# Adding the output bias on VectorE during the copy out of PSUM, with the prologue and the end reordered

## The chip, the core and the metric

The kernel runs on one core of one Trainium2 chip. The metric is the device time of one execution in microseconds. TensorE (PE), VectorE (DVE), ScalarE (ACT), GpSimd (POOL) and SyncE (SP, which issues the DMAs) each have their own queue and work in order; they meet at semaphores.

## The reference, cut to what matters

Sixteen images of 128x128 pixels become 64 tokens each; 512 text tokens are appended; then comes one layer of linear attention over 8 heads with a decay, and a second part that, for these widths, adds the normalised value to itself once more.

```python
h = tok(x)                       # noisy linear, mish gate, W3, position code: 64 tokens
h = concatenate([h, txt])        # 576 tokens of 128 per batch entry
z = layernorm(h)
qkv = z @ qkv_w.T + qkv_b        # q, k through elu + 1; decay from z as well
num, den = causal sums of k*v and k, with decay, over the tokens so far
o = (num / den) @ out_w.T + out_b          # out_b is the output bias of this case
h = h + o * rsqrt(mean(o * o) + 1e-8) * norm_scale
h = h + layernorm(h)             # mean m and variance v: (h - m) / sqrt(v + 1e-5)
```

## The kernel before

The tokens are cut into chunks of 64. Two batch entries go side by side on the 128 partitions, and three chunks make a group: 8 pairs x 3 groups = 24 groups, numbered 0 to 23 (`LAST` is 23, `NEXT_LAST` 22). A software pipeline runs over `STEPS`, c = -2 to 23. In step c, TensorE does the scores, state and sums of group c (`cur`), the q, k, v and decay products of group n = c+1 (`new`), the output projection of group m = c-1 (`old`), and the transpose of the normalised input of a = c+2 (`ahead`). VectorE and GpSimd also finish group e = c-2 (scaling, residual) and f = c-3 (second layernorm and result). The order on every engine is written out by hand; the semaphores only hold it back.

The parts that the change touches:

- `project(g)` (L453): the product of the attention output `oT` with the output weights into `o_ps`, three 128x128 products (L460). Ahead of them a bf16 product of `ones_b` and `bias_o` (L457) puts the bias into `o_ps`. `bias_o` holds the bias as three bf16 parts in three rows, split by VectorE (`split_output_bias`, L747) and copied by ScalarE (`output_bias`, L579).
- ScalarE copies `o_ps` to `oc` (L638). `square` (L598) reads `oc`, then VectorE computes `ms` (L770), GpSimd `rr` (L900), VectorE `tt` (L776), GpSimd the residual sum `h2` (L937).
- `statistics` (L718) computes mean and variance on VectorE (L720, L724) and then two small operations, variance plus epsilon (L727) and the negated mean (L728). GpSimd makes `rn` (`rn2` for the second layernorm, L905) and the normalised `xn` (L932) or `y` (L916).
- Prologue: images are done in three pieces, `IMAGE`: pairs 0, 1 to 3, 4 to 7. `image_gate`, `image_inner` and `image_h` are TensorE products, `mish` is on ScalarE, `image_u` and `image_out` are on VectorE.
- End: after the last step the groups 21, 22 and 23 are still to be finished. `turn(g)` (L436) transposes the attention output; in step 23 it stands ahead of `inter(c, 2)` (the product of q and the state, L396), in all other steps behind it.

## Time and profile before

| what | before |
|---|---|
| median of 3 timed runs | 266.99 us (266.7 to 267.95) |
| the profiled execution, its own time | 265.96 us |
| its span, first to last instruction | 264.2 us |
| TensorE busy | 236.6 us, 90% of the span |
| VectorE busy | 189.1 us, 72% |
| mean granted clock of TensorE | 0.98 of full speed |

The profiled execution has 1.8 us around its span. Times inside the trace are counted from the start of the span. A step of the pipeline is the distance between two `make_q` products (L488): 9.26 us from 113.13 to 122.39.

### The profile page before, as it was taken

To read this page: it belongs to the slowest core of one execution; us is meant where nothing else is said; L and a number is where in the kernel's file an instruction comes from. 1 tells how busy PE (TensorE), PEld (TensorE's weight loads), DVE (VectorE), ACT (ScalarE), POOL (GpSimd) and SP (SyncE) were. 2 spreads that over 40 slices of the span, in tenths; PEclk is the share of its full clock that TensorE was granted. 3 is DMA by queue.
4 is the path that set the end of the run, shared out by engine and by line. 5 is a ranking of instruction groups with operands and counts; after the bars stand their busy time and mean duration, and the time that the engine had idled before them with its cause. 6 is when DMAs were issued, how large, how long until landed. Compare 5 with 4: busy or idle time off the path is not lost.

```text
span 264.2 us, 13781 instructions
## 1 busy us (share of the span) xinstructions
PE 236.6 (90%) x5750; PEld 184.5 (70%) x5750; DVE 189.1 (72%) x846; ACT 165.2 (63%) x467; POOL 169.6 (64%) x320
## 2 busy tenths in 40 slices
PE   4777989999989999999999999999999999999600
PEld 1434668788777787878777887877878787877500
DVE  2566656687777797779768876976977797776572
ACT  2263636776756777677667767765776777776311
POOL 7033303429749767977886797678579778754754
PEclk9999999999999999999999999999999999999975
DMA  5901112011122223212321221231122222203012
GB/s 153 268 4 40 35 40 64 20 47 57 42 62 75 58 71 81 63 62 65 92 61 52 77 79 49 71 88 55 51 82 59 69 63 63 59 26 79 18 45 60
DMA packets 26306, 17.20 MB, mean 65 GB/s; under 512 B 3458, under 2 KB 25602, under 8 KB 26244
## 3 DMA queue, kind: packets, MB, share of 16 engines
q1 hardware_dynamic: 25828, 16.12, 21.6%
q8 instruction: 46, 0.75, 1.2%
q10 hardware_dynamic: 416, 0.20, 0.3%
q14 instruction: 16, 0.13, 0.2%
HBM read 6.47 MB, written 4.72 MB: 42 GB/s over the span
## 4 chain that ended last, share of the span: by engine, by line
PE 83%; DVE 6%; POOL 3%; ACT 2%; DMA 2%; issue 2%; SPq 1%; POOLq 0%; DVEq 0%
PE bankVS L355 15%; PE bankN L412 12%; PE bankX L488 8%; PE bankX L492 7%; PE bankVS L480 6%; PE bankN L396 6%; PE bankVS L460 6%; PE bankST L431 5%; PE bankX L514 4%; PE bankVS L448 3%; PE bankX L469 3%; PE bankVS L360 3%; DMA wts<-in_weights 2%; PE bankVS L457 1%; POOL rn L905 1%
## 5 line engine op out<-in xcount | busy, mean ns | idle before, releaser
L596 ACT ACTIVATE A<-bankVS 128x512 f32<-128x512 f32 x72 | 43.0, 597 | 23.8 <-PE bankVS L360 23.8
L900 POOL TENSOR_TENSOR rr<-ms,minus_half 128x3 f32<-128x3 f32 x24 | 21.1, 878 | 50.3 <-DVE ms L770 50.2
L412 PEld LDWEIGHTS bankN<-vp,A 64*64 64x64 f32 x2304 | 45.3, 134 | 6.3 <-issue 2.1
L412 PE MATMUL bankN<-vp,A 64*64 64x17 f32 x2304 | 47.4, 205 | 1.8 <-issue 1.8
L355 PE MATMUL bankVS<-qbd,k 64*64 64x256 f32 x576 | 47.7, 396 | 0.2 <-ACT A L596 0.2
L927 POOL TENSOR_TENSOR rn<-ve,minus_half 128x3 f32<-128x3 f32 x24 | 20.5, 853 | 26.9 <-DVE ve L728 26.9
L916 POOL TENSOR_SCALAR y<-h,sc,rn 128x128 f32<-128x128 f32 x68 | 35.9, 539 | 2.3
L735 DVE TENSOR_TENSOR S<-bankST,cst 128x136 f32<-128x136 f32 x64 | 19.0, 298 | 20.8 <-PE bankST L431 20.5
L932 POOL TENSOR_SCALAR xn<-h,rn 128x128 f32<-128x128 f32 x72 | 32.0, 457 | 2.5
L720 DVE BATCH_NORM_STATS2 stat<-h 128x6 f32<-128x128 f32 x144 | 32.2, 279 | 0.0
L480 PEld LDWEIGHTS bankVS<-wf,xT 128*128 128x128 f32 x144 | 20.2, 190 | 6.4
L625 ACT ACTIVATE ek<-bankX,minus_one 128x384 f32<-128x384 f32 x24 | 13.9, 581 | 15.6 <-PE bankX L492 15.6
L937 POOL TENSOR_TENSOR h<-h,tt 128x384 f32<-128x384 f32 x22 | 22.2, 1010 | 2.1 <-DVE tt L776 2.1
L488 PE MATMUL bankX<-xT,wf 128*128 128x384 f32 x48 | 21.9, 537 | 1.6 <-ACT xT L643 1.6
L905 POOL TENSOR_TENSOR rn<-ve,minus_half 128x3 f32<-128x3 f32 x24 | 20.8, 865 | 3.1 <-DVE ve L728 3.1
L492 PE MATMUL bankX<-xT,wf 128*128 128x384 f32 x48 | 21.8, 536 | 0.0
L396 PE MATMUL bankN<-S,q 64*64 64x68 f32 x512 | 21.7, 236 | 0.0
L776 DVE SCALAR_TENSOR_TENSOR tt<-oc,rr,scale 128x128 f32<-128x128 f32 x69 | 19.5, 338 | 2.8 <-POOL rr L900 2.8
L843 DVE SCALAR_TENSOR_TENSOR k<-ek,bankX 128x384 f32<-128x384 f32 x24 | 13.3, 554 | 11.3 <-ACT ek L625 11.3
L431 PE MATMUL bankST<-vp,ktok 64*64 64x68 f32 x512 | 21.4, 237 | 0.0
L360 PE MATMUL bankVS<-neg_b,ident_b 64*64 64x256 bf16 x288 | 21.0, 269 | 0.0
L480 PE MATMUL bankVS<-wf,xT 128*128 128x136 f32 x144 | 20.6, 279 | 0.0
(122 smaller groups left out, 521.4 us busy)
## 6 DMA issues: line engine op xcount, KB each, us to landing
qbd<-q SPq DMA_DIRECT2D x92, 48.0 KB, 1.9
result<-y SPq DMA_DIRECT2D x46, 96.0 KB, 2.4
h<-in_txt SPq DMA_DIRECT2D x32, 96.0 KB, 2.8
h<-in_txt SPq DMA_DIRECT2D x16, 64.0 KB, 2.4
pix<-in_patches SPq DMA_DIRECT2D x1, 512.0 KB, 6.4
h<-himg SPq DMA_DIRECT2D x7, 64.0 KB, 2.7
pix<-in_patches SPq DMA_DIRECT2D x1, 384.0 KB, 4.9
wts<-in_weights SPq DMA_DIRECT2D x1, 324.0 KB, 4.6
```

What stands on the lines that cost most here:

```text
L355: pe.matmul(sc_ps[C * half:C * half + C, hh, :], k[r][ch, x0:x0 + C], qbd[r][ch, :, x0:x0 + C], start=True, stop=False, skip_group_check=True)
L360: mm = pe.matmul(sc_ps[C * half:C * half + C, hh, :], ident_b[ch, ch], neg_b[ch, None, :].broadcast_to([C, HB, C]), start=False, stop=True ...
L396: mm = pe.matmul(nd_ps[rows_of(half, hh), half, SB * j:SB * j + SB], q[r][ch, x0:x0 + C], S[j][ch, half, :], start=False, stop=False, skip ...
L412: mm = pe.matmul(nd_ps[rows_of(half, hh), half, c0:c0 + W1E], A[j][tok, hh, h4, :], vp[r][tok, j, HB * hh + h4, :], start=False, stop=(h4 ...
L431: mm = pe.matmul(st_ps[C * hh:C * hh + C, half, :], ktok[r][tok, j, C * hh:C * hh + C], vp[r][tok, j, HB * hh:HB * hh + HB, :], start=(T % ...
L480: mm = pe.matmul(v_ps[:, j, :], xT[g % GROUPS][:, P * j:P * j + P], wf_of["vd"], start=True, stop=True, skip_group_check=True)
L488: pe.matmul(xqk_ps, wf_of["q"], xT[g % GROUPS][:, :], start=True, stop=True).then_inc(s_qps, 1)
L492: pe.matmul(xqk_ps, wf_of["k"], xT[g % GROUPS][:, :], start=True, stop=True).then_inc(s_kps, 1)
L596: act.activation(A[j][:, :, :, :].rearrange("p b h l -> p b (h l)"), sc_ps, ACT.Relu).then_inc(s_A, 1)
L720: ins = dve.bn_stats(stat[:, j, :], src[:, j, :])
L916: ins = pool.tensor_scalar(y[r][:, j, :], h2[r][:, j, :], sc2[r][:, j:j + 1], rn2[r][:, 1, j:j + 1], ALU.mult, ALU.add)
L932: ins = pool.tensor_scalar(xn[ar][:, j, :], h[a % H_RING][:, j, :], rn[ar][:, 0, j:j + 1], rn[ar][:, 1, j:j + 1], ALU.mult, ALU.add)
```

## The change

The output bias is no longer a product. `bias_o` becomes a plain float32 row on all partitions, and VectorE adds it while it copies `o_ps` to `oc` (`copy_projection`), at the end of its step, behind `vp`. ScalarE's copy (L638), the product L457, the bf16 split and its three small copies go away, with two memsets of GpSimd. For the first layernorm VectorE no longer computes the negated mean; GpSimd reads the mean itself and subtracts. In the prologue VectorE makes the first `xT`, the statistics of group 1 come right behind it, and `image_inner(2)`, `image_h(1)`, `image_u(1)`, `image_u(2)` and `image_out(1)` stand later in their queues. `image_inner(2)` writes to another bank (`bankST`). At the end `turn(22)` goes behind `inter`, the result of group 21 is written by ScalarE instead of GpSimd, `inverse_rms(22)` goes ahead of `inverse_deviation(21)`, and the first half of the statistics of group 22 (`out_moments`) goes ahead of the scaling of group 23.

```diff
@@ project(g), TensorE
-                if g == 0:
-                    pe.wait_ge(s_bias, 1)
                 pe.wait_ge(s_oT, g + 1)
-                pe.matmul(o_ps, ones_b[:, :], bias_o[:, None, :].broadcast_to([P, TILES, D]), start=True, stop=False,
-                          skip_group_check=True)
                 for j in range(TILES):
-                    mm = pe.matmul(o_ps[:, j, :], oT[g % GROUPS][:, P * j:P * j + P], w_of["o"], start=False,
+                    mm = pe.matmul(o_ps[:, j, :], oT[g % GROUPS][:, P * j:P * j + P], w_of["o"], start=True,
                                    stop=True, skip_group_check=True)
@@ the loop over steps, TensorE
-                if c == -1:
-                    image_inner(2)
...
-                if c == LAST:
-                    turn(m)
                 if new:
                     make_k(n)
+                if c == -1:
+                    pe.wait_ge(s_rows_read, 1)
+                    image_inner(2)
                 if cur:
                     add_state(c, 2)
                     inter(c, 2)
-                if old and c < LAST:
+                if old:
                     turn(m)
                 if new:
                     cumulate(n)
-                if c == -1:
-                    image_h(1)
...
                 if c == -1:
                     scores(n, 0)
+                    image_h(1)
@@ ScalarE
-            output_bias()
...
-                if old:
-                    act.wait_ge(s_ops, m + 1)
-                    act.activation(oc[mr][:, :, :], o_ps, ACT.Copy).then_inc(s_oc, 1)
...
-                if ahead:
+                if ahead and a > 0:
                     act.wait_ge(s_xTps, a + 1)
...
-            act.wait_ge(s_ops, LAST + 1)
-            square(LAST, o_ps)
+            act.wait_ge(s_oc, LAST + 1)
+            square(LAST, oc[LAST % GROUPS])
+            r = (LAST - 2) % GROUPS
+            act.wait_ge(s_rn2, 3 * (LAST - 2) + 3)
+            act.wait_ge(s_out[r], 32 * ((LAST - 2) // GROUPS))
+            for j in range(TILES):
+                ins = act.activation(y[r][:, j, :], h2[r][:, j, :], ACT.Identity, scale=sc2[r][:, j:j + 1],
+                                     bias=rn2[r][:, 1, j:j + 1])
+            ins.then_inc(s_y, 1)
@@ VectorE, spread() is the second half of what was statistics()
-                dve.tensor_scalar(ve[:, 0, :], mv[:, :, 1], eps, None, ALU.add)
-                dve.tensor_scalar(ve[:, 1, :], mv[:, :, 0], -1.0, None, ALU.mult).then_inc(s, 1)
+                ins = dve.tensor_scalar(ve[:, 0, :], mv[:, :, 1], eps, None, ALU.add)
+                if s is s_st2:
+                    ins = dve.tensor_scalar(ve[:, 1, :], mv[:, :, 0], -1.0, None, ALU.mult)
+                ins.then_inc(s, 1)
...
+            def spread_rows():
                 dve.tensor_copy(scale[:, :], row_ps["ns"])
+                dve.tensor_copy(bias_o[:, :], row_ps["o"]).then_inc(s_rows_read, 1)
+
+            def copy_projection(g):
+                dve.wait_ge(s_ops, g + 1)
+                dve.tensor_tensor(oc[g % GROUPS][:, :, :], o_ps, bias_o[:, None, :].broadcast_to([P, TILES, D]),
+                                  ALU.add).then_inc(s_oc, 1)
...
+                    dve.wait_ge(s_xTps, 1)
+                    dve.tensor_scalar(xT[0][:, :], xqk_ps, 1.0, None, ALU.add).then_inc(s_xT, 1)
+                    ahead_statistics(1)
+                if c == -1:
                     image_u(1)
...
+                if c == -1:
+                    image_u(2)
...
+                if 0 <= c - 1:
+                    copy_projection(c - 1)
+                if c == -1:
+                    p0, np_ = IMAGE[1]
+                    image_out(1, himg[:, p0:p0 + np_, :])
@@ VectorE after the loop
             mean_square(NEXT_LAST)
+            copy_projection(LAST)
             scale_out(NEXT_LAST, oc[NEXT_LAST % GROUPS])
             mean_square(LAST)
             add_residual(NEXT_LAST)
-            scale_out(LAST, o_ps)
+            out_moments(NEXT_LAST)
+            scale_out(LAST, oc[LAST % GROUPS])
             add_residual(LAST)
-            out_statistics(NEXT_LAST)
+            out_spread(NEXT_LAST)
             out_statistics(LAST)
@@ GpSimd
-                    pool.tensor_tensor(rn[ar][:, 1, :], ve[ar][:, 1, :], rn[ar][:, 0, :], ALU.mult).then_inc(s_ln, 1)
+                    pool.tensor_tensor(rn[ar][:, 1, :], mv[ar][:, :, 0], rn[ar][:, 0, :], ALU.mult).then_inc(s_ln, 1)
...
+            inverse_rms(NEXT_LAST)
             inverse_deviation(LAST - 2)
-            inverse_rms(NEXT_LAST)
-            normalise_out(LAST - 2, range(TILES)).then_inc(s_y, 1)
             inverse_rms(LAST)
```

**In a middle step.** TensorE's queue around the projection of a group, before (L514 is the transpose of k, L469 that of the next input, L355 the scores of the next group):

```order
L514 MATMUL bankX<-cst,k 128x128 [waits k_ready]
L514 MATMUL bankX<-cst,k 128x128 x2
L457 MATMUL bankVS<-bias_o,ones_b 128x384 [waits oT_copied]
L460 MATMUL bankVS<-wts,oT 128x128 x3
L469 MATMUL bankX<-cst,xn 128x128 [waits ktok_copied,ln_steps]
L469 MATMUL bankX<-cst,xn 128x128 x2
L355 MATMUL bankVS<-qbd,k 64x256 [waits clipped,A_masked,oT_copied,q_blocks0,k_ready]
```

And with the change (L453 is now the projection, L507 the transpose of k):

```order
L507 MATMUL bankX<-cst,k 128x128 [waits k_ready]
L507 MATMUL bankX<-cst,k 128x128 x2
L453 MATMUL bankVS<-wts,oT 128x128 [waits oT_copied]
L453 MATMUL bankVS<-wts,oT 128x128 x2
L462 MATMUL bankX<-cst,xn 128x128 [waits ktok_copied,ln_steps]
L462 MATMUL bankX<-cst,xn 128x128 x2
L351 MATMUL bankVS<-qbd,k 64x256 [waits clipped,A_masked,oT_copied,q_blocks1,k_ready]
```

The product L457 is gone, and the wait on `oT_copied` has passed to the first product of the projection. VectorE's queue behind the same place before (L720 and L724 begin the second layernorm's statistics, L735 copies the state):

```order
L852 RECIPROCAL rden<-bankN 128x24 [waits sums_ready]
L854 TENSOR_TENSOR on<-bankN,rden 128x384 [waits norm_steps]
L860 TENSOR_TENSOR vp<-vs,vp 128x24x16 [waits dk_ready]
L720 BN_STATS stat<-h 128x6 [waits h2_ready]
L720 BN_STATS stat<-h 128x6 x2
L724 BN_AGGR mv<-stat 128x2 [waits stat2_steps]
L724 BN_AGGR mv<-stat 128x2 x2
L727 TENSOR_SCALAR ve<-mv 128x3 [waits stat2_steps]
L728 TENSOR_SCALAR ve<-mv 128x3
L735 TENSOR_TENSOR S<-bankST,cst 128x136 [waits state_added]
```

And with the change (L748 is the new copy with the bias):

```order
L854 RECIPROCAL rden<-bankN 128x24 [waits sums_ready]
L856 TENSOR_TENSOR on<-bankN,rden 128x384 [waits norm_steps]
L862 TENSOR_TENSOR vp<-vs,vp 128x24x16 [waits dk_ready]
L748 TENSOR_TENSOR oc<-bankVS,bias_o 128x384 [waits o_product]
L707 BN_STATS stat<-h 128x6 [waits h2_ready]
L707 BN_STATS stat<-h 128x6 x2
L713 BN_AGGR mv<-stat 128x2 [waits stat2_steps]
L713 BN_AGGR mv<-stat 128x2 x2
L716 TENSOR_SCALAR ve<-mv 128x3 [waits stat2_steps]
L718 TENSOR_SCALAR ve<-mv 128x3
L730 TENSOR_TENSOR S<-bankST,cst 128x136 [waits state_added]
```

The copy stands between `vp` and the statistics and waits for `o_product`, the projection.

**In the prologue.** TensorE's queue from the first input transpose to the transpose of k of group 0, before (L306 with 128x512 is `image_inner(2)`, L314 is `image_h(1)`, L503 and L507 are `cumulate(0)`):

```order
L469 MATMUL bankX<-cst,xn 128x128 [waits ln_steps,cst_loaded]
L469 MATMUL bankX<-cst,xn 128x128 x2
L488 MATMUL bankX<-xT,wf 128x384 [waits xT_copied,weights_folded]
L480 MATMUL bankVS<-wf,xT 128x136 x3
L306 MATMUL bankVS<-pix,w 128x512 x2
L492 MATMUL bankX<-xT,wf 128x384 [waits q_ready]
L503 MATMUL bankVS<-L,cst 64x24 [waits u_ready,before_steps]
L503 MATMUL bankVS<-L,cst 64x24
L507 MATMUL bankVS<-before,all_ones 64x24 x2
L314 MATMUL bankST<-wts,u 128x128 [waits u_ready]
L314 MATMUL bankST<-wts,u 128x128 x2
L514 MATMUL bankX<-cst,k 128x128 [waits k_ready]
```

And with the change:

```order
L462 MATMUL bankX<-cst,xn 128x128 [waits ln_steps,cst_loaded]
L462 MATMUL bankX<-cst,xn 128x128 x2
L481 MATMUL bankX<-xT,wf 128x384 [waits xT_copied,weights_folded]
L473 MATMUL bankVS<-wf,xT 128x136 x3
L485 MATMUL bankX<-xT,wf 128x384 [waits q_ready]
L302 MATMUL bankST<-pix,w 128x512 [waits rows_read]
L302 MATMUL bankST<-pix,w 128x512
L496 MATMUL bankVS<-L,cst 64x24 [waits u_ready,before_steps]
L496 MATMUL bankVS<-L,cst 64x24
L500 MATMUL bankVS<-before,all_ones 64x24 x2
L507 MATMUL bankX<-cst,k 128x128 [waits k_ready]
L507 MATMUL bankX<-cst,k 128x128 x2
```

The image product 128x512 now follows `make_k` (it was in front of it), and `image_h(1)` has gone from behind L507 to behind the scores, below this piece.

**At the end.** GpSimd's queue from the second layernorm of group 21 on, before:

```order
L905 TENSOR_TENSOR rn<-ve,minus_half 128x3 [waits stat2_steps]
L907 TENSOR_TENSOR rn<-ve,rn 128x3 [waits rn2_steps]
L908 TENSOR_SCALAR sc<-rn 128x3
L900 TENSOR_TENSOR rr<-ms,minus_half 128x3 [waits mean_square,stored0,rn2_steps]
L916 TENSOR_SCALAR y<-h,sc,rn 128x128 x3
L900 TENSOR_TENSOR rr<-ms,minus_half 128x3 [waits mean_square]
L905 TENSOR_TENSOR rn<-ve,minus_half 128x3 [waits stat2_steps]
L907 TENSOR_TENSOR rn<-ve,rn 128x3 [waits rn2_steps]
L908 TENSOR_SCALAR sc<-rn 128x3
L916 TENSOR_SCALAR y<-h,sc,rn 128x128 [waits stored1,rn2_steps]
```

And with the change:

```order
L907 TENSOR_TENSOR rr<-ms,minus_half 128x3 [waits mean_square]
L912 TENSOR_TENSOR rn<-ve,minus_half 128x3 [waits stat2_steps]
L914 TENSOR_TENSOR rn<-ve,rn 128x3 [waits rn2_steps]
L915 TENSOR_SCALAR sc<-rn 128x3
L907 TENSOR_TENSOR rr<-ms,minus_half 128x3 [waits mean_square,stored0,rn2_steps]
L912 TENSOR_TENSOR rn<-ve,minus_half 128x3 [waits stat2_steps]
L914 TENSOR_TENSOR rn<-ve,rn 128x3 [waits rn2_steps]
L915 TENSOR_SCALAR sc<-rn 128x3
L923 TENSOR_SCALAR y<-h,sc,rn 128x128 [waits stored1,rn2_steps]
L912 TENSOR_TENSOR rn<-ve,minus_half 128x3 [waits stat2_steps]
```

The first `rr` (group 22) has passed the three operations of group 21, and the products that wrote `y` of group 21 are gone from this queue.

## Rows read from the trace of the kernel before

**Rows 1.** The page's part 1, busy us, share of span, instructions.

```profile
PE 236.6 (90%) x5750; PEld 184.5 (70%) x5750; DVE 189.1 (72%) x846; ACT 165.2 (63%) x467; POOL 169.6 (64%) x320
```

**Rows 2.** One middle step; stretch, us, busy of PE, PEld, DVE, ACT, POOL, clock, DMA.

```profile
113.13:122.39 9.26, 9.26 (x245) 7.40 (x244) 7.62 (x36) 6.75 (x20) 6.91 (x13) 1.00 0.27 77
```

**Rows 3.** The chain of work that ended last, middle step; start us, us, what.

```profile
119.99 0.16 PE bankVS L457
120.15 0.67 PE bankVS L460 x6
```

**Rows 4.** Groups of instructions by line and shape; busy us, mean ns, idle before.

```profile
L638 ACT ACTIVATE oc<-bankVS 128x384 f32<-128x384 f32 x23 | 11.3, 491 | 9.1 <-PE bankVS L460 9.1
...
L728 DVE TENSOR_SCALAR ve<-mv 128x3 f32<-128x3 f32 x48 | 7.6, 159 | 0.0
...
L457 PEld LDWEIGHTS bankVS<-bias_o,ones_b 128*128 128x128 bf16 x24 | 2.3, 98 | 1.0 <-DVE oT L866 0.8
...
L715 DVE TENSOR_TENSOR himg<-bankST,pos_b 128x384 f32<-128x384 f32 x1 | 0.6, 558 | 0.7 <-PE bankST L314 0.7
```

**Rows 5.** VectorE in the same step, by time; start us, us, idle before in brackets.

```profile
120.39 0.55 DVE L860 TENSOR_TENSOR vp<-vs,vp 128x384 f32<-128x384 f32 x1
...
123.89 0.55 DVE L805 SCALAR_TENSOR_TENSOR q<-eq,bankX 128x384 f32<-128x384 f32 x1
...
124.78 0.85 DVE L776 SCALAR_TENSOR_TENSOR tt<-oc,rr,scale 128x128 f32<-128x128 f32 x3
...
127.70 0.30 DVE L735 TENSOR_TENSOR S<-bankST,cst 128x136 f32<-128x136 f32 x1 [1.07 <-PE bankST L431]
```

**Rows 6.** TensorE in the same step, by time.

```profile
126.44 0.91 PE L492 MATMUL bankX<-xT,wf 128*128 128x384 f32 x2
...
127.92 0.26 PE L503 MATMUL bankVS<-L,cst 64*64 64x24 f32 x4
```

**Rows 7.** All engines in the prologue, by time.

```profile
17.04 0.62 DVE L709 SCALAR_TENSOR_TENSOR u<-bankN,bias,gm 128x384 f32<-128x384 f32 x1 [0.16 <-PE bankN L306]
...
17.37 0.52 PE L469 MATMUL bankX<-cst,xn 128*128 128x128 f32 x3 [0.45 <-POOL xn L932]
17.67 0.94 ACT L583 ACTIVATE bias_o<-part 1x128 bf16<-1x128 bf16 x3
18.64 0.49 ACT L643 ACTIVATE xT<-bankX 128x384 f32<-128x384 f32 x1
...
19.27 0.88 PE L488 MATMUL bankX<-xT,wf 128*128 128x384 f32 x2 [1.38 <-ACT xT L643]
...
20.69 1.88 PE L306 MATMUL bankVS<-pix,w 128*128 128x512 f32 x4
...
23.64 0.74 DVE L709 SCALAR_TENSOR_TENSOR u<-bankVS,bias,gm 128x512 f32<-128x512 f32 x1
...
24.87 0.30 PE L503 MATMUL bankVS<-L,cst 64*64 64x24 f32 x4 [1.66 <-DVE before L837]
...
28.25 0.91 PE L488 MATMUL bankX<-xT,wf 128*128 128x384 f32 x2 [0.19 <-ACT xT L643]
```

**Rows 8.** The chain of work that ended last, at the end.

```profile
245.95 0.41 issue
...
249.27 0.88 POOL rn L905
...
250.72 0.88 POOL rr L900
251.60 1.92 POOL y L916 x3
...
254.37 0.88 DVE tt L776 x3
...
255.83 0.60 DVE stat L720 x3
...
257.12 0.85 POOL rn L905
```

67 lines of the change are left out of this document (26 added, 41 removed).

## The prediction

> **What bounds the kernel now.** I read the page's busy shares first: TensorE is busy for 90% of the span, VectorE for 72%, ScalarE and GpSimd for less [rows 1]. A middle step says more than this average: in 9.26 us TensorE is busy for 9.26, at a clock of 1.00, VectorE for 7.62, ScalarE for 6.75, GpSimd for 6.91 [rows 2]. So in the middle one TensorE product follows the other, and a microsecond less of products is a microsecond less of time, as long as no other engine comes late. The chain of waits confirms it: through a middle step it stays on TensorE, and the bias product L457 has its own piece there, 0.16 us [rows 3]. Only the two ends are different: in the prologue TensorE waits 1.38 us for the first `xT` and 1.66 us for `before` [rows 7], and at the end the chain runs through GpSimd and VectorE [rows 8]. I take the three stretches apart.
>
> **The middle steps.** *Removed on TensorE.* The group list has L457 24 times; its weights load takes 98 ns [rows 4]. On the path a product counts with its piece of the chain, 0.16 us [rows 3], not with its longer row in the list, because the ends of products overlap. Steps 1 to 21 hold 21 of the 24; the last three are counted at the end. 21 x 0.16 = 3.4 us. Its weights load stood under the work before it; that of the first L460 will stand there instead. I take 0 to 3.4 as bounds and 3.4 as the value, since TensorE shows no idle in this step at all.
>
> *Added on VectorE.* The trace has no bias copy, but it has the same form: one 128x384 operand in PSUM, one 128x128 row repeated, an addition: L715 on bankST, 558 ns [rows 4]. Behind `vp` a following instruction starts about 0.48 after it (`vp` starts at 120.39 and takes 0.55 [rows 5]; starts overlap ends by some 0.07). So the copy costs VectorE 0.5 us a step, and L728, which goes for the first layernorm only, gives back at most its 0.16, by its overlap rather 0.08 [rows 4]. Does the copy have to wait for its projection? The three products end at 120.82 (120.15 + 0.67) before [rows 3], 0.16 earlier now, and `vp` ends at 120.94 [rows 5]: no.
>
> *Who waits for the later work?* Everything on VectorE behind the copy comes about 0.4 us later. q was ready at 124.44 [rows 5], and `make_k`, which needs it, starts at 126.44 [rows 6]: 2.0 us of room. `tt` moves from 124.78 to about 125.25 [rows 5]; with GpSimd's 2.3 us of idle in a step [rows 2] nobody misses it. `before`, made behind it, is needed at 127.92 [rows 6]. Then VectorE comes to L735 at 127.70, where it stood idle for 1.07 us, waiting for TensorE [rows 5]. That pause is the cover: 1.07 - 0.42 (copy less L728) - 0.16 (shorter step) leaves 0.5 us. From there on VectorE is in step with TensorE again. If this cover were gone, the copy would cost up to 21 x 0.5 = 10 us.
>
> *Taken from ScalarE.* The copy L638, 491 ns [rows 4]. ScalarE had idle time in the step (6.75 of 9.26 busy [rows 2]); the next things it does wait for TensorE. 0 us. `square` now waits for VectorE's copy, which is done at about 121.4, while ScalarE comes to it only behind `xT` and the first scores' relu, both of which wait for products behind the projection. 0 us.
>
> A rule of the Trainium skill speaks against the 3.4 us: "Trainium Kernel Development and Optimization", Performance Expectations, says that busy time of products is a bad measure of TensorE and that the busy share of weights loads is a good one. By it a step has 7.40 us of loads in 9.26 [rows 2], there is room left, and the product is worth its load, 0.10 us, not 0.16: 21 x 0.10 = 2.1 us. In this step the product row leaves no gap, so I stay with 0.16 and give the rule a chance below.
>
> **The prologue.** The first input transpose ends at 17.89 (17.37 + 0.52), but ScalarE starts `xT` at 18.64, because it loads its table and makes three bias copies up to 18.61 [rows 7]. Now VectorE makes it. VectorE had finished the split and the constants before 17.04 (it waited there [rows 7]), and four of those operations go, so it is free. 17.9 + 0.56 (by L715 [rows 4]) + 0.14 to the product (19.13 to 19.27 [rows 7]) = 18.6 instead of 19.27: 0.7 us.
>
> From 19.27 to the next `make_q` at 28.25 it took 8.98 us [rows 7]. `make_k` stood behind `image_inner(2)` (20.69, 1.88 us), and `cumulate` at 24.87 waited for VectorE, which had done statistics and the 0.74 us of `image_u(2)` first [rows 7]. Now `make_k` starts when q is there, 2.05 us after `make_q` in a middle step (122.39 [rows 2] to 124.44 [rows 5]), takes 0.9, and `image_inner(2)` takes its 1.9 less the overlap, 1.7, behind it, while VectorE gets `before` ready without the 0.74 and without the statistics. Counted from `make_q`, `cumulate` comes after 4.7 instead of 5.6 us (24.87 - 19.27): 0.9 us. The rest is the same work in another order (scores before `image_h(1)`); the extra wait of the state product for `image_out(1)` falls together with that for `xT`, 0.1 us at most either way. Together 1.6 to 1.7 us; I take 1.7, bounds 0.7 and 2.2. Step 0 keeps its length, since `image_h(2)` and `image_out(2)` stay in it.
>
> **The end.** The order of step 23 puts `turn(22)` between the two products that stood 0.41 us apart [rows 8]; with the bias product that is 0.5 us earlier, and the copy of group 22 on VectorE eats 0.5 of it. So VectorE reaches its last `oT` copy 0 to 0.1 us earlier. Then the order helps. GpSimd did `rn` of group 21 at 249.27 and only at 250.72 `rr` of group 22 [rows 8]. `ms` of group 22 comes one `oT` copy and one small operation behind the statistics, at 249.27 + 0.6 = 249.9, so `rr` now runs 249.8 to 250.7 instead of 250.72 to 251.60. The three `y` of 1.92 us no longer stand before `rr` of group 23. VectorE is next: copy of group 23 to 251.15, `tt` 0.9, `ms` 0.15, residual 0.56, moments 0.6 (the stat piece at 255.83 [rows 8]), and `tt` of group 23 starts at 253.4 instead of 254.37. Behind it the moments of group 22 are already done, 0.6 less. Sum 1.5: `rn` of group 22 starts at 255.6 instead of 257.12 [rows 8], and what follows is unchanged. ScalarE writes `y` of group 21 in the meantime; nothing is queued behind it before 256. I take 1.5, bounds 0.5 and 1.8.
>
> **The sum.** 1.7 + 3.4 + 1.5 = 6.6 us. The profiled execution took 265.96 us, 1.8 more than its span of 264.2; it becomes 259.4. The median of the timed runs is 1.0 above it, so the forecast for the median is 266.99 - 6.6 = 260.4 us.
>
> **Rivals.**
> 1. *The product's place is not freed in full.* TensorE's step could be set by loads or by round trips through ScalarE and VectorE instead of by columns. With 0.10 a step: 266.99 - 1.7 - 2.1 - 1.5 = 261.7. With nothing: 263.8. For it: 7.40 us of loads in a step. Against it: no idle of TensorE in the step [rows 2]. Chance 0.12 and 0.12.
> 2. *The ends give less.* Only the earlier `xT` (0.7) and half of the end (0.8) with 3.4: 262.1. For it: at the ends many waits stand close together, and I placed them. Chance 0.10.
> 3. *Slower: VectorE becomes the bound.* Place: the copy at the end of the step holds the VectorE queue until `o_product`, and L735 at 127.70 comes late. With the whole copy uncovered a step grows by 0.5 - 0.16 = 0.34: 21 x 0.34 - 3.2 = +3.9, 270.9 us. It decides from 0.5 us of further delay a step. Against it: 1.07 us idle [rows 5]. Chance 0.05.
> 4. *No change.* A gain eaten up by stalls like the 0.41 us "issue" [rows 8]: 266 to 268. Chance 0.03.
> 5. As forecast, 259.0 to 262.0: 0.54; better still, where VectorE's shorter queue frees more: 0.04.
>
> **The numbers.** A change of 0.5% is 1.3 us, about what a measurement of this kernel can tell. Faster (below 265.7): all but rivals 3 and 4, 0.92; same 0.03, slower 0.05. The range of 8 in 10 goes from 258.6 to 263.8; it holds the forecast and rivals 1 and 2.
>
> **What the changed profile would show.** Steps of 9.10 between `make_q` products instead of 9.26, with TensorE without a gap; the copy at 0.56 us beside 0.4 to 0.6 us of idle before the third L735 line; the first `make_q` at 18.6 and the second at 26.6; from the last `make_q` on 1.5 us less. I am wrong if that idle before the state copy is gone and TensorE waits for VectorE, if steps stay at 9.26, or if the second `make_q` waits for `image_out(1)` or the mean of group 1.

## The result

| kernel | runs | median | range | profiled execution (span) |
|---|---|---|---|---|
| before | 4 | 266.89 us | 266.7 to 267.95 | 265.96 (264.2) |
| changed | 4 | 263.37 us | 262.66 to 264.27 | 262.74 (260.9) |

The changed kernel takes 0.9862 of the time of the kernel before (95% interval 0.9816 to 0.9908), so it is 3.5 us faster. It was timed a second time, later, on the same chip as three of the experiments: 263.74 us, ratio 0.9885 [0.9832, 0.9938]. The forecast was 260.4 us with a range of 258.6 to 263.8; the direction and the range held, the size was 3.0 us too large. Where those 3 us are is the question of what follows.

I cut both profiled executions at the `make_q` products of TensorE (L488 before, L481 after). All differences below are taken between those marks, so that a later start does not count as a slower step.

| stretch | before | changed | difference | forecast |
|---|---|---|---|---|
| start to the first `make_q` | 19.27 | 19.45 | +0.18 | -0.7 |
| first to second `make_q` | 8.98 | 8.20 | -0.78 | -0.9 to -1.0 |
| second to last `make_q` (22 steps) | 204.83 | 203.29 | -1.54 | -3.4 |
| last `make_q` to the end of the span | 31.12 | 29.96 | -1.16 | -1.5 |
| sum | 264.2 | 260.9 | -3.3 | -6.6 |

The regular step did not change at all: before it is 9.25, 8.91, 9.26 us in turn, and after it is 9.25, 8.90, 9.26. The 1.54 us come from steps that were longer than that in one execution: before there was one of 10.46 and one of 10.08 us, after the longest (behind the first one, which is 10.47 in both) is 9.82. The chain puts most of that down to pieces called "issue" between products, for which the trace shows no cause: 0.94 us at 72.50 and 0.45 at 183.94 before, 0.34 at 71.94 after. One at 71.9 to 74.8 us stands in six of the 14 executions that were traced (the two here and those of experiments 1, 4, 12 and 13), the others are in some executions and not in the rest. The 22 steps took 203.86 us in experiment 4, which is the kernel before without its bias product, and 203.89 to 204.54 in experiments 1, 2, 12 and 13, which are forms of the changed kernel with the same regular step. So the 1.54 us of one pair of executions can't be counted as a gain of the change.

### The profile page after: what moved, and what is told of

The parts are those of the page before. It is cut to its first block, busy times and chain, and to the rows that moved or that the text cites. A ratio compares the mean times of both kernels' runs of the same rounds, so it can differ in the third digit from the quotient of the medians.

```text
span 260.9 us, 13701 instructions
## 1 busy us (share of the span) xinstructions
PE 235.8 (90%) x5726; PEld 180.7 (69%) x5726; DVE 197.2 (76%) x843; ACT 155.9 (60%) x443; POOL 193.8 (74%) x315
## 4 chain that ended last, share of the span: by engine, by line
PE 85%; DVE 5%; POOL 3%; DMA 2%; ACT 1%; issue 1%; SPq 1%; POOLq 0%; DVEq 0%; ACTq 0%
PE bankVS L351 14%; PE bankN L408 12%; PE bankX L485 8%; PE bankX L481 8%; PE bankVS L453 6%; PE bankVS L473 6%; PE bankN L392 6%; PE bankST L428 5%; PE bankX L507 5%; PE bankX L462 5%; PE bankVS L445 3%; PE bankVS L356 3%; DMA wts<-in_weights 2%; POOL xn L939 1%; PE bankN L375 1%
## 5 line engine op out<-in xcount | busy, mean ns | idle before, releaser
L939 POOL TENSOR_SCALAR xn<-h,rn 128x128 f32<-128x128 f32 x72 | 57.3, 807 | 2.5
L408 PEld LDWEIGHTS bankN<-vp,A 64*64 64x64 f32 x2304 | 44.9, 134 | 4.7 <-issue 0.4
L408 PE MATMUL bankN<-vp,A 64*64 64x17 f32 x2304 | 47.0, 205 | 0.3 <-issue 0.3
L934 POOL TENSOR_TENSOR rn<-ve,minus_half 128x3 f32<-128x3 f32 x24 | 20.6, 859 | 23.1 <-DVE ve L716 23.1
L923 POOL TENSOR_SCALAR y<-h,sc,rn 128x128 f32<-128x128 f32 x65 | 28.7, 454 | 2.3
L912 POOL TENSOR_TENSOR rn<-ve,minus_half 128x3 f32<-128x3 f32 x24 | 26.7, 1113 | 2.1 <-DVE ve L718 2.1
L583 ACT ACTIVATE sq<-oc 128x128 f32<-128x128 f32 x72 | 21.2, 299 | 3.9 <-DVE oc L748 3.9
L768 DVE SCALAR_TENSOR_TENSOR tt<-oc,rr,scale 128x128 f32<-128x128 f32 x72 | 20.8, 344 | 3.3 <-POOL rr L907 1.0
L481 PE MATMUL bankX<-xT,wf 128*128 128x384 f32 x48 | 21.9, 537 | 0.7 <-DVE xT L820 0.7
L392 PE MATMUL bankN<-S,q 64*64 64x68 f32 x512 | 21.5, 237 | 0.6 <-DVE S L730 0.6
L453 PE MATMUL bankVS<-wts,oT 128*128 128x128 f32 x144 | 20.2, 276 | 1.2 <-DVE oT L873 1.0
```

The costliest lines, as they stand in the source:

```text
L392: mm = pe.matmul(nd_ps[rows_of(half, hh), half, SB * j:SB * j + SB], q[r][ch, x0:x0 + C], S[j][ch, half, :], start=False, stop=False, skip ...
L408: mm = pe.matmul(nd_ps[rows_of(half, hh), half, c0:c0 + W1E], A[j][tok, hh, h4, :], vp[r][tok, j, HB * hh + h4, :], start=False, stop=(h4 ...
L453: mm = pe.matmul(o_ps[:, j, :], oT[g % GROUPS][:, P * j:P * j + P], w_of["o"], start=True, stop=True, skip_group_check=True)
L481: pe.matmul(xqk_ps, wf_of["q"], xT[g % GROUPS][:, :], start=True, stop=True).then_inc(s_qps, 1)
L939: ins = pool.tensor_scalar(xn[ar][:, j, :], h[a % H_RING][:, j, :], rn[ar][:, 0, j:j + 1], rn[ar][:, 1, j:j + 1], ALU.mult, ALU.subtract)
```

## The profile after

The page, part 1, for the changed kernel: busy us, share of the span, instructions. It answers to [rows 1].

```profile
PE 235.8 (90%) x5726; PEld 180.7 (69%) x5726; DVE 197.2 (76%) x843; ACT 155.9 (60%) x443; POOL 193.8 (74%) x315
```

TensorE has lost 24 products and only 0.8 us of busy time. VectorE has 8 us more and ScalarE 9 us less, as the moved copy asks for. GpSimd has 24 us more, which the forecast does not have.

A middle step between two `make_q`, with the same columns as in [rows 2]:

```profile
130.13:139.39 9.26, 9.26 (x243) 7.19 (x235) 7.61 (x34) 6.29 (x19) 7.86 (x13) 1.00 0.24 66
```

TensorE shows no gap here either, 9.26 of 9.26, although a product is gone. So a step without a gap is no proof that TensorE is full. The chain of waits shows why, in the step whose like is [rows 3]:

```profile
136.73 0.53 PE bankX L507 x3
137.26 0.67 PE bankVS L453 x6
137.93 0.00 issue
137.93 0.52 PE bankX L462 x3
```

Before, the pieces from 119.99 on were 0.16 (bias product), 0.67 (projection, [rows 3]) and then this one, the transpose of the next input:

```profile
120.82 0.36 PE bankX L469 x3
```

0.16 + 0.36 is 0.52. The product's time has gone into the piece of the transpose, to the hundredth. What the transpose waits for is seen in the timeline of the changed kernel, all engines (start, us, idle before in brackets):

```profile
136.72 0.55 PE L507 MATMUL bankX<-cst,k 128*128 128x128 f32 x3
...
137.10 0.83 PE L453 MATMUL bankVS<-wts,oT 128*128 128x128 f32 x6
...
137.30 0.49 ACT L617 ACTIVATE ktok<-bankX 128x384 f32<-128x384 f32 x1 [0.27 <-PE bankX L507]
...
137.90 0.31 PEld L462 LDWEIGHTS bankX<-cst,xn 128*128 128x128 f32 x3 [0.16 <-issue]
137.93 0.52 PE L462 MATMUL bankX<-cst,xn 128*128 128x128 f32 x3
```

`turn_k` (L507) transposes k into bank X, ScalarE copies it out to `ktok` (L617), and `turn_x` (L462) writes the next input into the same bank X, so it has to wait for the copy. The copy ends at 137.79, `turn_x` starts 0.14 later. The weights load that waits shows 0.16 us of idle, which the view calls "issue"; the row of products shows none, because the projection's row (137.10 + 0.83) ends at 137.93, where `turn_x` starts. In the kernel before the copy ends just as closely ahead, at 120.51, and `turn_x` starts at 120.66:

```profile
120.02 0.49 ACT L634 ACTIVATE ktok<-bankX 128x384 f32<-128x384 f32 x1 [0.35 <-PE bankX L514]
...
120.66 0.52 PE L469 MATMUL bankX<-cst,xn 128*128 128x128 f32 x3
```

The distance is 0.15 us before and 0.14 after: in both kernels `turn_x` starts as soon as the copy lets it, and before, the bias product and the projection nearly filled the time of the copy. These rows were there to be read ahead of the change.

The groups, mean ns of one, with the projection's copy and GpSimd's work:

```profile
L939 POOL TENSOR_SCALAR xn<-h,rn 128x128 f32<-128x128 f32 x72 | 57.3, 807 | 2.5
...
L748 DVE TENSOR_TENSOR oc<-bankVS,bias_o 128x384 f32<-128x384 f32 x24 | 13.2, 548 | 1.1 <-PE bankVS L453 1.1
```

and the kernel before, its `xn`:

```profile
L932 POOL TENSOR_SCALAR xn<-h,rn 128x128 f32<-128x128 f32 x72 | 32.0, 457 | 2.5
```

The copy on VectorE costs 548 ns, forecast 558. GpSimd's normalizing operation went from 457 to 807 ns each. It has the same operands and shapes; what changed is its second operation, a subtraction in place of an addition. 72 of them cost 25 us more, about what GpSimd has more in all. In the prologue the first group of them stands on the path:

```profile
15.68 2.37 POOL L939 TENSOR_SCALAR xn<-h,rn 128x128 f32<-128x128 f32 x3
...
18.19 0.52 PE L462 MATMUL bankX<-cst,xn 128*128 128x128 f32 x3 [1.23 <-POOL xn L939]
...
19.45 0.88 PE L481 MATMUL bankX<-xT,wf 128*128 128x384 f32 x2 [0.74 <-DVE xT L820]
...
27.65 0.91 PE L481 MATMUL bankX<-xT,wf 128*128 128x384 f32 x2
```

Beside [rows 7]: from the start of `turn_x` to `make_q` it takes 1.26 us instead of 1.90, the forecast's 0.7 to within 0.06. But `turn_x` itself starts at 18.19 instead of 17.37. `cumulate` comes 4.77 us after `make_q` (forecast 4.7).

The chain at the end, answering to [rows 8]:

```profile
250.74 1.03 POOL rr L907
...
251.79 0.89 DVE tt L768 x3
...
253.84 0.85 POOL rn L912
```

`rn` of group 22 starts at 253.84 instead of 257.12. Of these 3.28 us, 2.14 were already there at the last `make_q` (231.01 and 233.15 in the chain); 1.14 us are the end's own. A part of them is no doing of the order: the end before has an "issue" piece of 0.41 us at 245.95 [rows 8], and this execution has none.

## The experiments

"Step" is the distance of two `make_q` products in a regular middle step. The median of the kernel before was 267.32, 267.69 and 267.57 us in the three sets of runs, each on one chip.

**1. The subtraction undone, alone.**

```diff
-                if s is s_st2:
-                    ins = dve.tensor_scalar(ve[:, 1, :], mv[:, :, 0], -1.0, None, ALU.mult)
+                ins = dve.tensor_scalar(ve[:, 1, :], mv[:, :, 0], -1.0, None, ALU.mult)
...
-                    pool.tensor_tensor(rn[ar][:, 1, :], mv[ar][:, :, 0], rn[ar][:, 0, :], ALU.mult).then_inc(s_ln, 1)
+                    pool.tensor_tensor(rn[ar][:, 1, :], ve[ar][:, 1, :], rn[ar][:, 0, :], ALU.mult).then_inc(s_ln, 1)
...
-                                                 rn[ar][:, 1, j:j + 1], ALU.mult, ALU.subtract)
+                                                 rn[ar][:, 1, j:j + 1], ALU.mult, ALU.add)
```

> The changed kernel with one part undone: VectorE computes the negated mean again for the first layernorm and GpSimd adds it instead of subtracting the mean. Theory A (GpSimd is slower with subtract: xn at 807 ns a piece in the changed kernel against 457 before): xn falls back to about 457 ns, the first make_q comes at about 18.6 us instead of 19.45, the steps keep their length of 9.25, the whole is 0.8 us faster than the changed kernel (about 262.6 median). Rival (the slow xn also holds back the transpose of the next input in each middle step): steps fall to about 9.10 and the whole gains another 3.3 us (about 259.3).

Measured: 264.84 us, ratio 0.9913 [0.9883, 0.9943]. `xn` takes 460 ns again, and the step stays at 9.25: GpSimd's longer work does not hold the middle. The first `make_q` came at 20.29 us, not earlier, and the expected 0.8 us can't be seen: the changed kernel did not run on this chip, and the time is within 0.2 us of that of experiment 2 (264.98), which ran there with the subtraction. What stood in the way is told with experiment 13.

**2 and 3. A product put back, in two places.** Both add a bf16 product of the bias product's size (128x384) to each group. One puts it where the bias product was, ahead of the projection's products; the other behind `turn_x`, ahead of the scores.

```diff
@@ experiment 2, project(g)
+                if g < N_GROUPS - 2:
+                    pe.matmul(o_ps, ident_b[:, :], ident_b[:, None, :].broadcast_to([P, TILES, P]), start=True, stop=True,
+                              skip_group_check=True)
@@ experiment 3, scores(g, 0)
+                    pe.matmul(bankS[:, 0, 0:GT].rearrange("p (t n) -> p t n", t=TILES), ident_b[:, :],
+                              ident_b[:, None, :].broadcast_to([P, TILES, P]), start=True, stop=True,
+                              skip_group_check=True)
```

> The changed kernel with a bf16 product of the size of the old bias product put back at its old place, between the transpose of k and the projection, in groups 0 to 21 (it multiplies two identity matrices and is overwritten, the output is that of the changed kernel). Theory B (the next transpose waits for ScalarE to copy k out of the same bank, and in the changed kernel this wait fills exactly the place of the bias product): the steps stay at 9.25 and the time is that of the changed kernel, 263.4. Rival (a product costs its 0.16 us wherever it stands, and the gain was lost somewhere else in the step): steps 9.41, 3.5 us slower, 266.9.

> The changed kernel with the same extra bf16 product, but behind the next input's transpose, ahead of the first scores of groups 2 to 23 (22 times; overwritten, the output is that of the changed kernel). Theory B: behind the wait nothing hides it, steps 9.41, 3.5 us slower than the changed kernel, about 266.9. Rival (the step is bound by weights loads, which leave room for a product): 2.1 us slower with a load of 0.10, or nothing.

Measured: 264.98 us (ratio 0.9945 [0.9913, 0.9978]) with steps of 9.25, 8.91, 9.26; and 268.73 us (1.0049 [1.0019, 1.0078]) with steps of 9.42, 9.06, 9.42. The same product costs nothing in one place and 0.16 us a step in the other; the two medians, on one chip, are 3.75 us apart. (The 263.4 us expected of experiment 2 are the changed kernel's on another chip.) The chain of experiment 2 has the old pieces back:

```profile
138.68 0.16 PE bankVS L453
138.84 0.67 PE bankVS L456 x6
139.51 0.36 PE bankX L465 x3
```

and that of experiment 3 has both, the wait inside `turn_x` and the product:

```profile
139.54 0.67 PE bankVS L455 x6
...
140.22 0.52 PE bankX L464 x3
140.74 0.16 PE bankVS L347
```

So 0.16 us is the right price of the product, and its old place is free of charge.

**4. The kernel before without the bias product, and nothing else changed.** It leaves the output bias out.

```diff
-                pe.matmul(o_ps, ones_b[:, :], bias_o[:, None, :].broadcast_to([P, TILES, D]), start=True, stop=False,
-                          skip_group_check=True)
...
-                    mm = pe.matmul(o_ps[:, j, :], oT[g % GROUPS][:, P * j:P * j + P], w_of["o"], start=False,
+                    mm = pe.matmul(o_ps[:, j, :], oT[g % GROUPS][:, P * j:P * j + P], w_of["o"], start=True,
```

> The kernel before with the bias product alone left out (so the output bias is not added at all; ScalarE still copies the projection). Theory B: steps stay at 9.25, since the wait for ScalarE's copy of k takes the place; only the end gains up to 0.3 us; 266.7 against 266.9. Rival (VectorE's new copy is what held the changed kernel's steps at 9.25): without that copy the steps fall to 9.10, 3.5 us faster, 263.4.

Measured: 266.38 us, ratio 0.9959 [0.9929, 0.9989], with steps of 9.25, 8.90, 9.26 and 0.52 us at `turn_x`. ScalarE still copies the projection here and VectorE has no copy. The missing gain therefore owes nothing to VectorE's new copy.

**5 to 7. k drawn forward, to make the copy come earlier.** On the changed kernel (5), on the kernel before (6), and on the changed kernel with the addition of experiment 1 (7).

```diff
@@ TensorE
+                    if new:
+                        make_k(n)
                     intra(c, 1)
-                if new:
+                if new and not cur:
                     make_k(n)
...
+                if new:
+                    turn_k(n)
                 if cur:
                     intra(c, 2)
-                if new:
-                    turn_k(n)
@@ VectorE: k ahead of copy_state(c, 2) instead of behind it
```

> The changed kernel with the work on k drawn forward: make_k is given to TensorE ahead of intra(c,1), turn_k ahead of intra(c,2), and VectorE's k ahead of the copy of the state, so that ktok, the copy for which the next input transpose waits, is made earlier. Nothing is left out. Theory that the wait for the ktok copy took the place of the bias product: the wait shrinks, TensorE's step goes from 9.25 to about 9.10 us, 21 steps give some 3.4 us against the changed kernel, about 260 us where that one has 263.4 (264 if only half of the wait goes). Rival, that the step is TensorE's own sum of matmuls and weight loads: steps stay at 9.25, the time stays at 263.4. Rival, that VectorE's state copy is as late as ktok: drawing k ahead of it delays the state, steps 9.3 or more and 264 to 266 us.

> The kernel before with the same reordering of the work on k and nothing else; its bias product stays. Nothing is left out. Theory of the ktok wait: there the wait is just covered by the product, so without the wait TensorE is full and steps stay 9.25, the time that of the kernel before within 0.3% (266.9 to 267.3). Rival, that the wait binds beside the product also: steps would shorten by up to 0.14 us, some 3 us faster. If the reordering itself costs something, this run shows it: steps over 9.25.

> The changed kernel with the work on k drawn forward and GpSimd's normalizing operation back to an addition of the negated mean (VectorE makes the negation again). Nothing is left out. By the theory of the ktok wait and the 0.8 us of the first normalization this is the fastest of the four: about 0.8 us below the one with k forward alone, 259 to 260 us. Rival, that GpSimd's slower operation is hidden in the prologue too: the same as with k forward alone. If the steps stay 9.25 here also, the ktok theory falls.

Measured: 275.28 us (ratio 1.0276 [1.0205, 1.0347]), 278.15 us (1.0392 [1.0304, 1.0481]) and 273.94 us (1.0233 [1.0164, 1.0302]). All three missed by far, on the wrong side. The steps are 9.75, 9.76, 9.48 (experiment 6: 9.82, 9.82, 9.55). The chain of experiment 5 through the same part of a step:

```profile
140.83 0.59 PE bankN L408 x32
141.42 0.14 issue
141.55 0.35 PE bankN L392 x8
141.90 0.46 PE bankVS L445 x22
...
143.05 0.59 PE bankN L408 x32
143.64 0.86 PE bankVS L453 x6
144.50 0.33 PE bankX L462 x3
```

The wait went as the theory said: `turn_x` has 0.33 us instead of 0.52. But the order costs more than it gives. In the changed kernel this is the same work:

```profile
134.19 0.43 PE bankN L408 x31
...
135.46 0.28 PE bankN L392 x8
135.73 0.35 PE bankVS L445 x24
```

The order of experiment 5 puts `intra(c, 2)` (the second L408 there) between `turn_k` and the projection, so TensorE changes twice more in a step between products of 64x64 and of 128x128 tiles. Around these changes the pieces grew: `intra` from 0.46 (behind other 64x64 products, at 136.27) to 0.59 us, and the projection from 0.67 (behind `turn_k`) to 0.86 us, together 0.32. The first `intra`, now behind `make_k`, grew by 0.16; 0.14 "issue" and 0.07 stand ahead of and in `inter` (L392), 0.11 more in `turn` (L445); 0.19 of the wait goes off. These pieces sum to 0.61 net, the step grew by 0.50; the rest is in smaller pieces that I did not follow. What a change of tile size costs, 0.1 to 0.2 us, I read from these rows; no run measured it by itself, and a part of the rest may be the later state copy. Experiment 6 could not answer by its time the question that it was made for, since the reordering cost it 0.57 us a step; its `turn_x` has 0.33 us in the chain where the kernel before has 0.36. Experiment 7, with the addition, is 1.34 us below experiment 5 on the same chip, with overlapping intervals and the first `make_q` at 18.15 instead of 20.51 us.

**8. The old end.** The changed kernel with the last step in its order of before.

```diff
+                if c == LAST:
+                    turn(m)
...
-                if old:
+                if old and c < LAST:
                     turn(m)
@@ y of group 21 on GpSimd, rr(22) behind the deviation of 21, the moments of group 22 in one piece
```

> The changed kernel with the last step's order as it was before: transpose of the output ahead of inter, y(21) on GpSimd, rr(22) behind the last deviation, the moments of the last output in one piece. Nothing is left out. If the rearranged end is what shortened the end, the stretch from the last make_q to the end goes from 29.96 back to about 31.1 us, and the time rises by 1.1 to 1.5 us, to 264.5 to 264.9. Rival, that the shorter end came from the shorter VectorE copy and the order is worth nothing: no change, 263.4.

Measured: 265.95 us, ratio 0.9963 [0.9924, 1.0001]. From the last `make_q` to the end it took 32.56 us, 2.6 more than in the changed kernel and 1 more than expected. The last two projections show where a part of it is, from the chain:

```profile
246.92 1.24 PE bankVS L453 x6
...
250.47 1.66 PE bankVS L453 x6
```

In the changed kernel both took 0.95. The granted clock of that stretch tells it:

```profile
247.00:250.00 3.00, 2.06 (x30) 1.61 (x30) 2.57 (x12) 0.99 (x6) 1.31 (x3) 0.54 0.11 27
```

The clock (the third number from the right) was 1.00 in the stretch from 245 to 247; here it is 0.54, and then 0.50 (1.2 instead of 2.4 GHz). This costs 0.29 + 0.71 = 1.0 us. Of the remaining 1.6 us, 0.56 are an "issue" piece at 246.00, in the step's last `intra`, which the changed kernel's first execution does not have and that of experiment 13 has in the new order (0.84 at 246.01). About 1.0 us is left for the order, close to the 1.1 us that were expected. In the timed runs this kernel is 1.7 us faster than the kernel before, where the changed one, on other chips, is 3.5 and 3.8 us faster.

**9 and 10. A shorter copy in the old order.** ScalarE copies one tile of the transposed k out of bank X and frees the bank; it fills the other two tiles of `ktok` from k in SBUF, untransposed. TensorE's instructions and their order are untouched. Left out is the transposed k of two tiles in the state update.

```diff
-                    act.activation(ktok[r][:, :, :], xqk_ps.rearrange("p (t n) -> p t n", t=TILES),
-                                   ACT.Copy).then_inc(s_kt, 1)
+                    act.activation(ktok[r][:, 0, :], xqk_ps[:, 0:P], ACT.Copy).then_inc(s_kt, 1)
+                    act.activation(ktok[r][:, 1:TILES, :], k[r][:, P:P * TILES].rearrange("p (t n) -> p t n", t=2),
+                                   ACT.Copy).then_inc(s_kt, 1)
@@ turn_x
-                    pe.wait_ge(s_kt, g)
+                    pe.wait_ge(s_kt, 2 * g - 1)
```

> The changed kernel in its own order, with the copy that turn_x waits for made shorter: ScalarE copies one of the three tiles of the transposed k out of bank X and signals turn_x; the two other tiles of ktok are then filled from k in SBUF, untransposed, so that bank X is free after a third of the copy. What it leaves out is the transposed k of two tiles in the state update; the instructions of TensorE are the same. Theory that the wait for the ktok copy holds TensorE: the copy's 0.49 us becomes about 0.28, turn_x starts when project is issued, the piece of 0.52 us at turn_x becomes 0.33, steps go from 9.25 to 9.06 to 9.10, and 21 of them give 3.2 to 4 us: 259.4 to 260.2 where the changed kernel has 263.4. Rival, that the step is the sum of TensorE's own work or of its switches between kinds of tiles: steps stay 9.25 and the time does not move.

> The kernel before with the same shorter copy and nothing else (the transposed k of two tiles left out in the same way, the bias product kept). Theory that there the product just covered the copy: turn_x has nothing to gain, steps stay at 9.25 and the time at that of the kernel before. Rival, that the copy held TensorE beside the product too: steps shorten by up to 0.14 us, up to 3 us faster.

Measured: 262.51 us (ratio 0.9822 [0.9765, 0.9878]) on the changed kernel, and 266.62 us (0.9976 [0.9935, 1.0016]) on the kernel before. The chain of experiment 9:

```profile
135.11 0.67 PE bankVS L453 x6
135.78 0.33 PE bankX L462 x3
```

and of experiment 10:

```profile
138.81 0.16 PE bankVS L457
...
139.64 0.33 PE bankX L469 x3
```

This pair decides on the wait. It is 0.52 - 0.33 = 0.19 us in the changed kernel and 0.36 - 0.33 = 0.03 in the kernel before; the bias product's 0.16 us is the difference. In experiment 9 steps of 9.06, 8.71 and 9.11 appear, what the forecast had promised; in experiment 10 the step goes from 9.25 to 9.22 only. The proof lies in the steps and not in the medians: 262.51 us is 1.2 below the changed kernel on the same chip (experiment 12), with overlapping intervals, and misses the expected 259.4 to 260.2; the profiled execution, 260.2, was the fastest of the six.

But the whole gain of experiment 9 in the 22 steps is 2.0 us, not 3.2 to 4: every second or third step is 9.29 to 9.39. In these steps the next thing is late already. The list of waits (total us, times, longest) has grown from one wait for `vp` to fourteen:

```profile
PEld bankN L375 <- DVE vp L863: 5.3, 14, 1.4
```

where the changed kernel has

```profile
PEld bankN L375 <- DVE vp L862: 1.4, 1, 1.4
```

`vp` on VectorE takes 1091 ns in the mean of the middle instead of 580:

```profile
L863 DVE TENSOR_TENSOR vp<-vs,vp 128x384 f32<-128x384 f32 x18 | 19.6, 1091 | 0.0
```

and the timeline of one such step shows it beside GpSimd's residual sum:

```profile
116.81 1.00 POOL L945 TENSOR_TENSOR h<-h,tt 128x384 f32<-128x384 f32 x1
...
116.93 1.30 DVE L863 TENSOR_TENSOR vp<-vs,vp 128x384 f32<-128x384 f32 x1
```

In the changed kernel that sum runs from 136.79 to 137.80, and `vp` starts at 137.63, near its end, and takes 0.58. Started 0.1 us behind the beginning of the sum, it takes 1.30 us, 0.42 of it after the sum has ended, and the chain of that step runs through it. One step later it starts 0.6 us behind the sum (126.52 and 125.92), takes 0.83 and ends again 0.42 after it. The Trainium skill, "SBUF — State Buffer", Who interferes with whom, says that VectorE and GpSimd share one port pair as an exclusive lock and that a VectorE instruction with two SBUF inputs contends with a GpSimd instruction that reads SBUF. `vp` has two such inputs, and the rows agree, though no run here took the sum away.

**12 and 13. The changed kernel and the one of experiment 1, side by side on one chip.** 12 is unaltered; the diff of 13 is that of experiment 1. (There is no experiment 11.)

> The changed kernel once more, unaltered, to be timed on the same chip as the kernel with the negated mean: 263.4 us as before, steps of 9.25 us, 8.20 us from the first to the second make_q, 29.9 to 30.0 us from the last make_q to the end.

> The changed kernel with VectorE's negation and GpSimd's addition back, once more, beside the changed kernel on the same chip. If GpSimd's subtraction (807 ns for 457 ns) costs the prologue what the trace of the changed kernel shows, this one is 0.6 to 0.8 us faster than the changed kernel, and its first make_q about 0.8 us earlier; rival, that the start of TensorE is set by something else in most executions: the two are equal within 0.3 us.

Measured: 263.74 us (262.69 to 265.37, 6 runs) and 263.30 us (262.42 to 266.04, 6 runs), ratios 0.9885 [0.9832, 0.9938] and 0.987 [0.9806, 0.9934]. No difference can be told. In both profiled executions the first `make_q` came late, at 20.21 and 20.35 us, with `xn` ready in time. The products of the images ahead of `turn_x` held it up, TensorE in experiment 12:

```profile
12.20 2.77 PE L295 MATMUL bankN<-pix,w 128*128 128x384 f32 x4
14.76 3.09 PE L295 MATMUL bankVS<-pix,w 128*128 128x512 f32 x4
17.68 1.45 PE L302 MATMUL bankN<-pix,w 128*128 128x384 f32 x4
18.97 0.49 PE L462 MATMUL bankX<-cst,xn 128*128 128x128 f32 x3
```

and the same products in the first execution of the changed kernel:

```profile
12.51 1.46 PE L295 MATMUL bankN<-pix,w 128*128 128x384 f32 x4
13.80 1.88 PE L295 MATMUL bankVS<-pix,w 128*128 128x512 f32 x4
15.51 1.45 PE L302 MATMUL bankN<-pix,w 128*128 128x384 f32 x4
```

The same eight products took 5.9 us in one execution and 3.3 in the other, and the four behind them 1.45 in both. The views print a granted clock of 1.00 for all of this stretch, but they do so also where the trace has no record of the clock. The trace's first record, of 1.00, begins at 17.18 us in experiment 12, right where the products become fast, and at 11.39 in the first execution of the changed kernel. All 14 traces divide in this way: in seven the record begins at 11.4 to 12.8 us and the first of these rows takes 1.46 us; in the other seven (experiments 1, 2, 4, 5, 10, 12 and 13) it begins at 16.0 to 17.2 and that row takes 2.77 to 2.90, nearly twice as much, as products do at the clock of 0.50 at the end. So the slow products ran ahead of the rise to full clock, most likely at the lower level of 1.2 GHz, although no record gives the level there. Ahead of the late rise TensorE was busy for 1.46, 2.00 and 2.00 us of the three stretches of 2 us from 10 us on (experiment 12); why the rise comes early in one execution and late in another is open.

With this the subtraction can be placed. Where the rise comes late, `turn_x` stands behind slow products in TensorE's queue and the 0.8 us of GpSimd is hidden (experiments 2, 5 and 12). Where it comes early, `turn_x` waits 0.66 to 1.23 us for `xn` with the subtraction (the first execution, experiments 3, 8 and 9), and in experiment 7, with the addition, it does not wait. The timed runs have no traces, so how often either start occurs in them is not known; on this chip the medians show no difference.

Experiment 12 also has its end 0.6 us longer, 30.55 us:

```profile
249.16 1.56 PE L453 MATMUL bankVS<-wts,oT 128*128 128x128 f32 x6 [1.00 <-DVE oT L873]
```

In the first execution of the changed kernel this projection took 0.94. The granted clock is 0.82 from 248 to 250 and 0.50 behind it here, and was 1.00 until 250 there. In the kernel before the clock is 1.00 until 252, and its last projection is over at 250.87. So the last projection of the changed kernel sometimes runs into the fall of the clock: here and in experiments 1 and 13 it does (1.56 to 1.65 us), in the first execution and in experiment 2 it does not (0.94).

## Why the prediction was right, and where it was wrong

**The middle, forecast -3.4 (0.16 a step), measured 0 a step.** The step that failed is "Its weights load stood under the work before it ... I take ... 3.4 as the value, since TensorE shows no idle in this step at all". The price of 0.16 us was right (experiment 3). What was wrong was the conclusion from no idle to full. A short wait on a semaphore at the head of a product is hidden in this profile, because the row of the product before it goes on until the next one starts (137.93 in the step above). The same row of 9.26 out of 9.26 holds in the changed kernel, where 0.19 us of every step is a wait. Rival 1, "The product's place is not freed in full", with round trips through ScalarE as its second cause, is what happened, with its value of 263.8 us for no gain at all. I gave it 0.12. The rule of the Trainium skill ("Trainium Kernel Development and Optimization", Performance Expectations) that I had weighed there gave the right doubt and a wrong size: the product was worth 0.16 us in experiment 3 and not the 0.10 of its load, and what took its place was one round trip through ScalarE.

**The deadline that I did not look at.** I asked of VectorE and ScalarE who would wait for their later work. I did not ask of TensorE what each product that follows the removed one waits for, and how long ahead it is ready. For `turn_x` the answer was in the timeline of before: copy done at 120.51, start at 120.66.

**VectorE's copy: right.** 548 ns instead of 558, and no TensorE product waited for it in the middle (experiment 4 has no such copy and the same steps). Rival 3, VectorE as the bound, did not come.

**The prologue, forecast -1.7, measured -0.6.** The earlier `xT` and the earlier `make_k` and `cumulate` came as worked out: from `turn_x` to `make_q` 0.64 us less, from the first to the second `make_q` 0.78 less (forecast 0.9 to 1.0). The 8.98 us stand in all four profiles that start as the kernel before does, give or take 0.01, and the 8.20 in all that start as the changed one. What failed is a term that I had not made: the new subtraction on GpSimd was taken as free. The three `xn` of the first group take 2.37 instead of 1.52 us (1.32 with the addition in experiments 1, 7 and 13), and `turn_x` started 0.82 later.

The measured size also depends on when TensorE's clock rises. The second `make_q` comes at 27.65 us after and at 28.25 before, both with an early rise; the others with one come at 27.1 to 28.6 with the subtraction (experiments 3, 8 and 9) and at 28.6 in the old prologue (experiment 6). With a late rise it comes at 28.2 to 28.7 in the changed kernel's forms (experiments 1, 2, 5, 12 and 13) and at 30.0 and 30.5 in those of the kernel before (10 and 4): there the prologue gives 1.8 us in the mean, about the forecast. Most of the difference lies at the first `xT`: from `turn_x` to `make_q` the old prologue then needs 2.51 us, the new one 1.24.

**The end, forecast -1.5, measured -1.16.** The order does about what was worked out: with the old order the end is 1.6 us longer at an equal clock (experiment 8), or 1.0 without the "issue" piece. `rr` of group 23 at 250.74 took 1.03 us, where those of the kernel before took 0.88 and 0.82, and its VectorE successor came later by that. The size fell between the bounds of 0.5 and 1.8, but one pair of executions says little: with the new order the end took 29.93 to 31.46 us in nine executions, 30.6 in the mean, and with the kernel before and its forms (experiments 4, 6 and 10) 30.75 to 31.47 in four, 31.1 in the mean. The forecast left out two things that vary by as much as the gain: "issue" pieces of up to 0.84 us, of which it took the 0.41 us in [rows 8] for a fixed gap, and the fall of the clock, up to 0.7 us at the last projection.

**The sum.** In the two profiled executions 0.6 + 1.16 = 1.8 us are at places that the change touched, and 1.54 us are long steps that one execution lacked. The medians give 3.5 and 3.8 us for the changed kernel, and 2.5 and 2.3 for experiments 1 and 2, which undo parts of it that cost the steps nothing. A late rise of the clock, with which the prologue gives 1.8 instead of 0.6 us, can explain some of what is missing; the rest isn't shown. With the 1.8 us alone the median would have been 265.1, outside the range of 258.6 to 263.8. So the direction was right by the mechanism of the two ends, and that the range held was in part luck: its largest term, 3.4 us, gave nothing, and its upper end was set by a rival that I thought unlikely. I can show by experiments why the step did not shorten; why single steps are 0.2 to 1.2 us longer in one execution than in the next stays open.

## What to carry to other kernels

Before counting a removed instruction as gained, read in the timeline what its successors on that engine wait for and how much earlier that is ready; in this kernel a copy that ended 0.15 us ahead was no slack but a wait in disguise. An engine row without a gap doesn't say that the engine is full: put a spare product in the place in question, and where it costs nothing, something else is the bound at that place, here a round trip. An order that shortens a wait can lose more than the wait, as experiments 5 to 7 did, it seems at the changes of tile size; so look first for a shorter copy in the old order. And before a difference of 1 us between two traces is explained, look where the clock's first record begins, and for "issue" pieces: both differ between executions of one kernel.

## What the runs showed of the hardware that was not expected

- GpSimd's operation on 128x128 float32 with two scalars per partition took 454 to 461 ns as multiply and add, and 804 to 807 ns as multiply and subtract.
- A VectorE operation with two operands in SBUF took 548 to 580 ns, and up to 1301 ns when it started just behind the start of a GpSimd sum of 1.0 us.
- `intra`, 32 products of 64x64 tiles, took 0.43 to 0.48 us behind others of its kind and 0.59 us behind products of 128x128 tiles.
- The images' products in the prologue took 5.9 or 3.3 us. In the one case the trace's first record of the full clock begins at 17.18 us, behind most of them, in the other at 11.39, ahead of them. Where no record exists the views print 1.00.
- At the end, where TensorE has long pauses (it is busy for 1.41, 1.26, 0.83 and 0.69 of each 2 us from 242 to 250 in the changed kernel), the granted clock falls from 1.00 to 0.50, in some executions before or during the last projection, which then takes 1.56 to 1.66 us instead of 0.94.
